# Two-layer graph network, one core: the scale and weight preparation moves from the sorting stage into the first layer, and GpSimd makes the f16 identity

## The chip, the cores and the metric

The program runs on one core of one Trainium2 chip. The metric is the device time of one execution in microseconds (us), the median of several runs. The engines are TensorE (PE; its weight loads are PEld), VectorE (DVE), ScalarE (ACT), GpSimd (POOL) and SyncE (SP), which here issues most of the DMAs.

## The reference

Two residual layers on a graph of 3125 nodes with 128 features and 50000 directed edges (`src`, `dst`):

```
h = max(layernorm(x), 0)
x = x + segment_sum(h[src], dst) @ W0.T + b0                  # first layer
h = tanh(max(layernorm(x), 0) @ W_in + b_in)                  # second layer
for 12 steps:
    agg  = segment_sum(h[src], dst) / max(degree, 1)
    diff = tanh(gelu(agg @ W1 + b1) @ W2 + b2)
    h    = h + (diff - relu(clearance) * h) * 0.5
x = x + h
```

## The kernel before, in words

The edge list becomes a dense 3200 x 3136 matrix of edge counts, `adj` (f16, in SBUF), and every `segment_sum` is a matrix product with it (L867). The program has three blocks, and each engine runs its own written-out list of instructions in each; semaphores alone set the order between engines.

**First block (0 to about 303 us): sorting and building `adj`.** Two counting sorts put the edges into buckets. Each sort goes the same way: one-hot tiles and `values` on DVE (L409 and L518, L423), `counts` on PE (L586 with the triangular matrix `tri`, L592 with the f16 identity `eye`), ACT copies the counts (L325, `p_basec` and `q_basec`), `own_counts` on DVE (L440, L435), `ranks` on PE (L600), ACT copies these (L331), `row_one_hots` on DVE (L448) and `place_rows` on PE (L615). An overflow flag follows (PE L652, DVE L554). Then 25 rounds build `adj`: two one-hots on DVE (L564, L566), products on PE (L668), copies on ACT (L389).

**Second block** is a fallback that is skipped unless the flag is set.

**Third block (from 304.6 us): the layers.** The 25 node tiles are cut into 7 chunks of 4 or 3 tiles (`NCH`, `TILES`). For each chunk `c` of the first layer PE aggregates (50 matmuls of L867); after the third tile of the next chunk it multiplies by `w0t` (`product`, L879). DVE runs `residual(c)` (L1042 copies the sums out of PSUM, scaled, into `agg`, which `product` reads; L1048 and on add and reduce), then `add_bias(c-1)` (L1060), `inverse_root(c)` (L1066 to L1071) and `first_halves(c-1)` (L1076, L1078). ACT does the normalisation and the first `tanh`. The 12 steps follow.

In f16 products a float32 operand is split in two f16 halves, scaled by powers of two. Three groups of small DVE instructions work these scales out, all of them in the first block:

- `w_max` (L461 to L463, chained by `s_wm`): the largest magnitudes of W1, b1 and W2 on each partition. SP sends them through DRAM (`w_max_scratch`) to all partitions, `w_max_all`.
- the scales of the 12 steps, from `clearance` (L474 to L486): `decay`, `bound`, `unscale`, `scale`. Twenty instructions, each waiting for the one before (`link`).
- the scales of the weights and the halves of W1 and W2 (L538 to L551): 14 instructions chained in the same way, after `s_wmall`.

They read W1 and W2, which SP loads at the start with the other weights. DVE's first work is a cast of the f32 identity (made by GpSimd, `s_const`) into `ident_f16` (L397), and later it copies the transposed W0 out of PSUM (`w0t`, L455).

Of the kernel before, what the change touches and what calls it, by code (L numbers as in the profile page):

```python
# [5 lines left out]
ALU = mybir.AluOpType  # L6
# [42 lines left out]
def graph_layers_kernel(nc, x, src, dst, W0, b0, W_in, b_in, W1, b1, W2, b2, clearance, out):  # L49
# [39 lines left out]
    with ExitStack() as ctx:  # L89
# [81 lines left out]
        w1_f32 = in_work(HID)  # L171
        w2_flat = in_work(HID)
        w2_f32 = w2_flat.rearrange("p (h d) -> p h d", h=2)
        w_max_all = in_work(P * 3)
        w0_f32 = in_work(D)
        ln_squares = in_work(4 * D).rearrange("p (b d) -> p b d", d=D)
        ln_sum, ln_neg_mean, ln_sq, ln_var, ln_root, ln_inv, ln_tmp, ln_shift = (in_work(KT) for _ in range(8))
        zeros = in_work(CH, F16)
        a16, rank1, rank2 = in_work(C1, F16), in_work(C1, F16), in_work(C2, F16)
# [18 lines left out]
        tab_low, tab_mid = (in_rdeg(KT * CLASSES, F16) for _ in range(2))  # L198
        mid_oh = [region[:, 0:CLASSES * WC // 2].bitcast(F16) for region in (work, state)]
# [9 lines left out]
        def edge_rows(dram, tile):  # L209
# [22 lines left out]
            sem("s_hi0"), sem("s_lo0"), sem("s_cn"))  # L232
        s_wm, s_wmout, s_wmall = sem("s_wm"), sem("s_wmout"), sem("s_wmall")
# [3 lines left out]
        N_WLOADS = 9  # L237
# [24 lines left out]
        with nc.Block() as block:  # L262
            @block.sync
            def _(sp):
# [6 lines left out]
                sp.dma_start(w1_f32, W1).then_inc(s_w, 16)  # L271
                sp.dma_start(w2_f32, W2.rearrange("(h p) n -> p h n", p=P)).then_inc(s_w, 16)
# [11 lines left out]
                sp.wait_ge(s_wm, 7)  # L284
                with nc.allow_non_contiguous_dma("three words a partition"):
                    sp.dma_start(w_max_dram.rearrange("(p c) -> p c", c=3), w_max[:, 6:9]).then_inc(s_wmout, 16)
                sp.wait_ge(s_wmout, 16)
                sp.dma_start(w_max_all, w_max_dram.rearrange("(a n) -> a n", a=1).broadcast_to([P, 3 * P]))\
                    .then_inc(s_wmall, 16)

            @block.gpsimd
            def _(pool):
# [11 lines left out]
                pool.affine_select(out=tri, in_=tri, compare_op=ALU.is_ge, fill=0.0, base=-1,  # L304
                                   pattern=[[1, P]], channel_multiplier=-1).then_inc(s_tri, 1)
# [6 lines left out]
            def _(act):  # L312
# [80 lines left out]
            def _(dve):  # L393
                link = Chain(dve, s_cd)
                dve.wait_ge(s_edges, 16 * N_EDGES)
                dve.wait_ge(s_const, 1)
                nc.vector.tensor_copy(ident_f16[:, :], ident[:, :]).then_inc(s_id, 1)  # L397
# [56 lines left out]
                dve.wait_ge(s_w0t, 1)  # L454
                nc.vector.tensor_copy(w0t, ps[7][:, 0:D]).then_inc(s_w0t, 1)  # L455


                small = Chain(dve, s_wm)
                dve.wait_ge(s_w, 16 * N_WLOADS)
                for i, w in enumerate((w1_f32, b1_col[:, :], w2_flat)):  # L460
                    small(nc.vector.tensor_reduce(w_max[:, i:i + 1], w, AX.X, ALU.max))  # L461
                    small(nc.vector.tensor_reduce(w_max[:, 3 + i:4 + i], w, AX.X, ALU.min))
                small(nc.vector.scalar_tensor_tensor(w_max[:, 6:9], w_max[:, 3:6], -1.0, w_max[:, 0:3],  # L463
                                                     ALU.mult, ALU.max))
# [719 lines left out]
```

## Time and the profile before

| | us |
|---|---|
| median of 3 runs (lowest, highest) | 1435.79 (1435.78, 1436.09) |
| the profiled execution | 1436.3 |
| its span, first to last instruction | 1434.6 |
| PE busy in the span | 1276.7 (89%) |
| DVE busy | 906.9 (63%) |
| ACT busy | 325.2 (23%) |
| POOL busy | 7.0 |

The span leaves 1.7 us of the execution's own time outside it. The busy shares are means over stages of different kinds: the first 303 us are sorting and building, the rest are the layers.

### The profile page before, as it was taken

The numbers are of one execution on the slowest core, as the hardware profiler recorded it, in microseconds if no ns is written. First come the engines' busy times: TensorE is split into PE (matmuls) and PEld (weight loads), VectorE is DVE, ScalarE is ACT, GpSimd is POOL, SyncE is SP. The second block draws the span as 40 slices with busy tenths as digits, with TensorE's granted clock in tenths as the row PEclk, the third lists the DMA queues.
The fourth block names the chain that finished last, engine by engine and source line by source line (L and its number), as shares of the span: only waits on it lengthen the run. The fifth ranks groups of instructions, "written<-read, shape, count | busy, mean of one in ns | idle before, by whom it ended". The sixth has DMA issues, their size and how long they took to land.

```text
span 1434.6 us, 21632 instructions
## 1 busy us (share of the span) xinstructions
PE 1276.7 (89%) x9386; PEld 737.3 (51%) x9386; DVE 906.9 (63%) x1300; ACT 325.2 (23%) x697; POOL 7.0 (0%) x16
## 2 busy tenths in 40 slices
PE   3656647789999999999999999999999999999995
PEld 2523545555545555555555555555555555555553
DVE  7999999954445556565555555556564555555554
ACT  0500338845511111111111111111111111111111
POOL 1000000000000000000000000000000000000000
PEclk9668979999999999999999999999999999999998
DMA  4000000011000000000000000000000000000100
GB/s 118 8 0 0 1 2 1 1 67 40 34 1 1 0 1 1 1 1 1 1 1 1 0 1 1 1 1 0 1 1 1 1 0 1 1 1 1 46 21 25
DMA packets 11916, 13.94 MB, mean 10 GB/s; under 512 B 1997, under 2 KB 10414, under 8 KB 11438
## 3 DMA queue, kind: packets, MB, share of 16 engines
q1 hardware_dynamic: 10484, 11.98, 2.7%
q8 instruction: 74, 1.21, 0.3%
q10 hardware_dynamic: 1338, 0.59, 0.1%
q14 instruction: 20, 0.16, 0.0%
HBM read 7.67 MB, written 4.89 MB: 9 GB/s over the span
## 4 chain that ended last, share of the span: by engine, by line
PE 66%; DVE 9%; ACT 2%; issue 1%; DVEq 0%
PE psum L867 52%; PE psum L925 7%; PE psum L915 6%; DVE work L1131 1%; DVE work L1124 1%; DVE state L1133 1%; ACT work L1024 1%; DVE work L1119 1%; DVE parts L1140 1%; DVE work L1116 1%; DVE parts L1142 1%; DVE agg L1100 0%; DVE work L1106 0%; PE psum L879 0%; PE psum L894 0%
## 5 line engine op out<-in xcount | busy, mean ns | idle before, releaser
L867 PE MATMUL psum<-adj,parts 128*128 128x512 f16 (+2 forms) x4550 | 895.0, 353 | 20.5 <-DVE parts L1142 14.4
L867 PEld LDWEIGHTS psum<-adj,parts 128*128 128x128 f16 x4550 | 441.1, 98 | 422.1 <-DVE parts L1142 19.8
L1100 DVE TENSOR_TENSOR agg<-psum,rdeg 128x512 f32<-128x512 f32 (+2 forms) x84 | 52.4, 624 | 287.7 <-PE psum L867 287.7
L1024 ACT ACTIVATE work<-work 128x512 f32<-128x512 f32 (+1 forms) x84 | 49.0, 584 | 713.4 <-DVE work L1124 713.4
L1019 ACT ACTIVATE work<-psum,b_col,gelu_scale 128x512 f32<-128x512 f32 (+2 forms) x168 | 112.1, 717 | 154.6 <-PE psum L915 154.6
L925 PE MATMUL psum<-w_half,work 128*128 128x128 f16 x1800 | 115.3, 220 | 9.1 <-DVE work L1119 7.5
L925 PEld LDWEIGHTS psum<-w_half,work 128*128 128x128 f16 x1800 | 106.3, 98 | 32.2 <-issue 22.1
L1119 DVE SCALAR_TENSOR_TENSOR work<-work,mlp_scale 128x512 f16<-128x512 f32 (+2 forms) x168 | 115.1, 685 | 6.0
L915 PE MATMUL psum<-work,w_half 128*128 128x512 f16 (+2 forms) x504 | 109.4, 353 | 2.7 <-DVE work L1106 1.8
L1116 DVE TENSOR_SCALAR work<-work,mlp_scale 128x512 f16<-128x512 f32 (+2 forms) x168 | 75.4, 449 | 41.6 <-ACT work L1019 41.6
L1131 DVE SCALAR_TENSOR_TENSOR work<-state,decay,work 128x512 f32<-128x512 f32 (+1 forms) x84 | 58.4, 695 | 54.7 <-ACT work L1024 54.7
L389 ACT ACTIVATE adj<-psum 128x490 f16<-128x490 f32 (+1 forms) x175 | 79.7, 565 | 28.2 <-PE psum L668 28.1
L1124 DVE SCALAR_TENSOR_TENSOR work<-psum,out_unscale,rows 128x512 f32<-128x512 f32 (+1 forms) x84 | 57.9, 689 | 44.1 <-PE psum L925 44.1
L448 DVE TENSOR_TENSOR adj<-work,agg 128x6656 f16<-128x6656 f16 x21 | 74.5, 3618 | 2.2 <-PE psum L615 1.3
L915 PEld LDWEIGHTS psum<-work,w_half 128*128 128x128 f16 x504 | 45.4, 98 | 58.9 <-DVE work L1106 20.3
L615 PE MATMUL psum<-adj 128*128 128x64 f16 (+1 forms) x1066 | 39.6, 201 | 29.0 <-DVE adj L448 29.0
L656 PE MATMUL psum<-adj,agg 128*128 128x448 f16 x175 | 61.7, 359 | 0.0
L586 PE MATMUL psum<-adj,agg 128*128 128x448 f16 (+3 forms) x168 | 34.6, 372 | 28.8 <-DVE adj L518 16.0
L1142 DVE SCALAR_TENSOR_TENSOR parts<-state,scale,parts 128x512 f16<-128x512 f32 (+1 forms) x77 | 53.5, 694 | 2.7
L1133 DVE SCALAR_TENSOR_TENSOR state<-work,state 128x512 f32<-128x512 f32 (+1 forms) x84 | 53.3, 634 | 2.9
L1106 DVE TENSOR_TENSOR work<-agg,work 128x512 f16<-128x512 f32 (+2 forms) x84 | 52.6, 626 | 2.9
L668 PE MATMUL psum<-work,rdeg 128*128 128x98 f16 x416 | 34.3, 214 | 21.6 <-DVE work L566 11.3
(157 smaller groups left out, 703.7 us busy)
## 6 DMA issues: line engine op xcount, KB each, us to landing
x_scratch<-parts SPq DMA_DIRECT2D x1, 1600.0 KB, 6.0
parts<-x_scratch SPq DMA_DIRECT2D x1, 1600.0 KB, 7.0
rdeg<-rdeg_scratch SPq DMA_DIRECT2D x1, 1568.0 KB, 7.5
work<-x_scratch SPq DMA_DIRECT2D x4, 256.0 KB, 2.7
x_scratch<-work SPq DMA_DIRECT2D x4, 256.0 KB, 2.0
work<-x_scratch SPq DMA_DIRECT2D x3, 192.0 KB, 2.5
x_scratch<-work SPq DMA_DIRECT2D x3, 192.0 KB, 1.8
work<-in_L_gnn_W SPq DMA_DIRECT2D x2, 128.0 KB, 2.5
```

The lines of the kernel that those rows point to most:

```text
L389: nc.scalar.activation(adj[:, k * NP + lo:k * NP + hi], ps[j][:, 0:hi - lo], ACT.Copy)\
L448: nc.vector.tensor_tensor(pairs(ring[i % len(ring)], P), over_places(rank[:, i * u:(i + 1) * u], P), iota_over(u // 2, P), ALU.is_equal).t ...
L867: last = nc.tensor.matmul(bank_of(n)[:, 0:width(c)], parts[:, at:at + D], adj[:, k * NP + cols(c).start:k * NP + cols(c).stop], start=(k = ...
L915: last = nc.tensor.matmul(HIDB[half][:, 0:width(c)], w1_half[hw][:, half * P:(half + 1) * P], agg_half[ha][:, 0:width(c)], start=(i == 0), ...
L925: last = nc.tensor.matmul(OUTB[:, a * D:(a + 1) * D], hid_half[half][ha][:, a * P:(a + 1) * P], w2_half[hw][:, half, :], start=(half == 0 ...
L1019: nc.scalar.activation(hid[half][:, 0:width(c)], HIDB[half][:, 0:width(c)], ACT.Gelu, bias=b1_col[:, half:half + 1], scale=gelu_scale[:, t ...
L1116: nc.vector.tensor_scalar(hi[:, 0:w], hid[half][:, 0:w], mlp_scale[:, 1:2], None, ALU.mult)\
L1119: nc.vector.scalar_tensor_tensor(lo[:, 0:w], hid[half][:, 0:w], mlp_scale[:, 1:2], hi[:, 0:w], ALU.mult, ALU.subtract).then_inc(t_hlo, 1)
L1124: nc.vector.scalar_tensor_tensor(by_tile(diff[:, 0:nodes(c)], c), by_tile(OUTB[:, 0:nodes(c)], c), out_unscale[:, :], row_over(b2_row, c), ...
L1131: nc.vector.scalar_tensor_tensor(d, s, decay[:, 1:2], d, ALU.mult, ALU.add).then_inc(t_cs, 1)
L1133: nc.vector.scalar_tensor_tensor(s, d, DT, s, ALU.mult, ALU.add).then_inc(t_state, 1)
L1142: nc.vector.scalar_tensor_tensor(lo, by_tile(s, c), scale[:, t + 1:t + 2], hi, ALU.mult, ALU.subtract)\
```

## The change

- The three groups of small DVE instructions leave the first block. `weights_max` and `step_scales` now stand in DVE's list of the third block behind the reciprocal of the degrees (L1084) and ahead of chunk 0; `weights_scaled` stands at the end of the turn of chunk 1, ahead of `residual(2)`.
- W1 and W2 are loaded later: SP waits for the last step of `own_counts` of the second sort (`q_prod`) and puts them into the upper end of `state`. The round trip of `w_max` through DRAM moves on SP from the first block to the third, behind the copy of `rdeg` and ahead of the store of chunk 0. `first_state(4)` on ACT waits until the weights are scaled, since `w_max_all` shares its place in `state`.
- DVE's cast of the identity goes: GpSimd fills and selects `ident_f16` itself, one memset and one affine select more, in the order `tri`, f16 identity, f32 identity. PE no longer waits for all of these at its start, but for each where it is first read.
- The copy of `w0t` moves from DVE to ACT, behind the copies of the first counts.

```
@@ sync, first block
-                sp.dma_start(w1_f32, W1).then_inc(s_w, 16)
-                sp.dma_start(w2_f32, W2.rearrange("(h p) n -> p h n", p=P)).then_inc(s_w, 16)
...
-                sp.wait_ge(s_wm, 7)
...
+                sp.wait_ge(q_prod, STEPS_2)
+                sp.dma_start(w1_f32, W1).then_inc(s_w12, 16)
+                sp.dma_start(w2_f32, W2.rearrange("(h p) n -> p h n", p=P)).then_inc(s_w12, 16)
@@ gpsimd, first block
+                pool.memset(tri, 1.0).then_inc(s_id, 1)
                 pool.memset(ident[:, :], 0.0).then_inc(s_id, 1)
-                pool.memset(tri, 1.0).then_inc(s_id, 1)
-                pool.wait_ge(s_id, 2)
+                pool.memset(ident_f16[:, :], 0.0).then_inc(s_id, 1)
+                pool.wait_ge(s_id, 3)
...
+                pool.affine_select(out=ident_f16[:, :], in_=ident_f16[:, :], compare_op=ALU.not_equal, fill=1.0, base=0,
+                                   pattern=[[-1, P]], channel_multiplier=1).then_inc(s_eye, 1)
@@ scalar, first block
                 copy_base(BASE1, PAIR1, KT, v1[0], p_base, p_basec)
+                act.wait_ge(s_w0t, 1)
+                nc.scalar.activation(w0t, ps[7][:, 0:D], ACT.Copy).then_inc(s_w0t, 1)
@@ vector, first block
                 dve.wait_ge(s_edges, 16 * N_EDGES)
-                dve.wait_ge(s_const, 1)
-                nc.vector.tensor_copy(ident_f16[:, :], ident[:, :]).then_inc(s_id, 1)
...
-                nc.vector.tensor_copy(w0t, ps[7][:, 0:D]).then_inc(s_w0t, 1)
...
@@ tensor, first block
                 pe.wait_ge(s_tri, 1)
-                pe.wait_ge(s_zero, 3)
-                pe.wait_ge(s_id, 3)
@@ sync, third block, chunk 0
+                        sp.wait_ge(s_wm, 7)
...
+                        sp.wait_ge(s_wmout, 16)
...
                     sp.wait_ge(u_x1, c + 1)
@@ scalar, third block
+                    if c == 4:
...
+                        act.wait_ge(s_wm, 21)
@@ vector, third block
                 nc.vector.reciprocal(rdeg_rows, rdeg_rows).then_inc(s_rdeg, 1)
+                weights_max()
+                step_scales()
                 for c in range(NCH):
                     residual(c)
...
                     if c >= 1:
                         first_halves(c - 1)
+                    if c == 1:
+                        weights_scaled()
```

The bodies of `weights_max`, `step_scales` and `weights_scaled` are the old instructions, word for word, but for the wait on `s_w12` at the head of the first.

DVE's list in the first block, behind `values` of the first sort. Before, with the copy of `w0t` and the seven instructions of `w_max` ahead of `own_counts` (L440):

```order
L423 TENSOR_TENSOR adj<-adj,rdeg 128x5200 x2
L455 COPY rows<-psum 128x128 [waits s_w0t]
L461 TENSOR_REDUCE w_max<-work 128x1 [waits s_w]
L462 TENSOR_REDUCE w_max<-work 128x1 [waits s_wm]
L461 TENSOR_REDUCE w_max<-b_col 128x1 [waits s_wm]
L462 TENSOR_REDUCE w_max<-b_col 128x1 [waits s_wm]
L461 TENSOR_REDUCE w_max<-work 128x1 [waits s_wm]
L462 TENSOR_REDUCE w_max<-work 128x1 [waits s_wm]
L463 SCALAR_TENSOR_TENSOR w_max<-w_max 128x3 [waits s_wm]
L440 TENSOR_TENSOR rdeg<-rdeg,adj 128x1300 [waits p_basec,s_wm]
```

The same place of the change:

```order
L422 TENSOR_TENSOR adj<-adj,rdeg 128x5200 x2
L439 TENSOR_TENSOR rdeg<-rdeg,adj 128x1300 [waits p_basec]
L439 TENSOR_TENSOR rdeg<-rdeg,adj 128x1300 [waits p_v]
L434 TENSOR_TENSOR adj<-adj,rdeg 128x1300 [waits p_v]
L439 TENSOR_TENSOR rdeg<-rdeg,adj 128x1300 [waits p_v]
```

The eight instructions are gone from here; `own_counts` follows `values` at once.

DVE's list at the start of the third block, before, from the reciprocal of the degrees to `residual(0)`:

```order
L1082 TENSOR_SCALAR rdeg<-psum 7x448
L1084 RECIPROCAL rdeg<-rdeg 7x448 [waits s_degmax]
L1042 TENSOR_SCALAR agg<-psum 128x512 [waits u_agg]
L1048 TENSOR_TENSOR work<-psum,work 128x512 [waits u_xin,u_y]
L1050 TENSOR_TENSOR work<-work,rows 128x512 [waits u_add]
```

The change at the same place, from the last instruction of `weights_max` (which follows the reciprocal) to `residual(0)`:

```order
L1053 SCALAR_TENSOR_TENSOR w_max<-w_max 128x3 [waits s_wm]
L1058 TENSOR_SCALAR decay<-decay 128x1 [waits s_wm]
L1059 TENSOR_SCALAR stat<-decay 128x1 [waits u_cf]
L1060 TENSOR_SCALAR stat<-stat 128x1 [waits u_cf]
L1061 TENSOR_TENSOR stat<-stat 128x1 [waits u_cf]
L1062 MEMSET bound 128x1 [waits u_cf]
L1064 TENSOR_SCALAR bound<-bound,stat 128x1 [waits u_cf] x12
L1067 TENSOR_SCALAR unscale<-bound 128x13 [waits u_cf]
L1069 TENSOR_SCALAR unscale<-unscale 128x13 [waits u_cf]
L1070 RECIPROCAL scale<-unscale 128x13 [waits u_cf]
L1007 TENSOR_SCALAR agg<-psum 128x512 [waits u_agg,u_cf]
```

Twenty-seven small instructions now stand between the reciprocal and the copy that `product(0)` reads.

DVE's list between the halves of chunk 0 (`first_halves(0)`) and `residual(2)`, before:

```order
L1071 TENSOR_TENSOR stat<-stat 128x3 [waits u_cf]
L1076 TENSOR_SCALAR parts<-state,scale 128x4x128 [waits u_st]
L1078 SCALAR_TENSOR_TENSOR parts<-state,scale,parts 128x4x128 [waits u_hi]
L1042 TENSOR_SCALAR agg<-psum 128x512 [waits u_y,u_agg]
L1048 TENSOR_TENSOR work<-psum,work 128x512 [waits u_x1out,u_ln,u_xin,u_y]
```

The change at the same place; `weights_scaled` has 14 rows here, and its last six are shown:

```order
L1084 TENSOR_SCALAR gelu_scale<-unscale,mlp_unscale 128x12 [waits s_wm]
L1085 TENSOR_TENSOR out_unscale<-mlp_unscale 128x1 [waits s_wm]
L1087 TENSOR_SCALAR w_half<-state,mlp_scale 128x256 [waits s_wm]
L1088 SCALAR_TENSOR_TENSOR w_half<-state,mlp_scale,w_half 128x256 [waits s_wm]
L1087 TENSOR_SCALAR w_half<-state,mlp_scale 128x256 [waits s_wm]
L1088 SCALAR_TENSOR_TENSOR w_half<-state,mlp_scale,w_half 128x256 [waits s_wm]
L1007 TENSOR_SCALAR agg<-psum 128x512 [waits u_y,u_agg,s_wm]
```

The copy for `product(2)` now stands behind them.

## Rows read from the trace of the kernel before

**Rows 1.** DVE's waits, 8 to 304 us: total, times, longest.

```profile
DVE adj L448 <- PE psum L615: 1.3, 1, 1.3
DVE parts L564 <- PE psum L668: 1.2, 1, 1.2
DVE adj L448 <- ACT work L331: 1.0, 1, 1.0
```

**Rows 2.** Windows, first layer: mean clock, busy PE, PEld, DVE, ACT, POOL, clock.

```profile
316.00:404.00 88.00, 82.79 (x475) 49.11 (x473) 38.31 (x99) 46.43 (x115) 0.00 (x0) 0.98 0.11 35
```

**Rows 3.** Timeline, program's start: start, duration, engine, line, [idle before <- releaser].

```profile
2.45 0.63 SPq L268 DMA_DIRECT2D state<-in_dst  x2
...
6.98 0.86 DVE L397 CAST ident_f<-ident 128x128 f16<-128x128 f32 x1 [6.98 <-POOL ident L302]
...
7.12 0.93 DVE L402 TENSOR_SCALAR state<-state 128x416 int32<-128x416 int32 x1
...
7.56 0.20 POOL L309 MEMSET agg<- 128x128 f16 x1
...
15.78 0.38 DVE L413 TENSOR_SCALAR state<-state 128x416 int32<-128x416 int32 x1
```

**Rows 4.** DMA issues up to 40 us: transfer, count, KB, us to landing.

```profile
work<-w_max_scratch SPq DMA_DIRECT2D x1, 192.0 KB, 3.8
...
work<-in_L_gnn_W SPq DMA_DIRECT2D x1, 64.0 KB, 2.2
```

**Rows 5.** Timeline, between `values` and `own_counts` of the first sort.

```profile
26.81 0.42 ACT L325 ACTIVATE rdeg<-psum 128x300 f16<-128x300 f32 x1 [2.60 <-PE psum L592]
...
29.38 0.28 DVE L455 COPY rows<-psum 128x128 f32<-128x128 f32 x1
...
31.96 1.71 DVE L440 TENSOR_TENSOR rdeg<-rdeg,adj 128x1300 f16<-128x1300 f16 x2
```

**Rows 6.** Timeline, between the sorts.

```profile
72.76 2.35 PE L615 MATMUL psum<-adj 128*128 128x50 f16 x52 [1.19 <-DVE adj L448]
73.12 0.14 DVE L474 TENSOR_SCALAR decay<-decay 128x1 f32<-128x1 f32 x1
...
77.67 0.31 DVE L490 RECIPROCAL work<-work 128x25 f32<-128x25 f32 x1
...
80.43 0.97 DVE L506 CAST rdeg<-psum 128x225 f16<-128x225 f32 x3
```

**Rows 7.** Timeline, after the second sort.

```profile
191.33 0.68 DVE L538 TENSOR_REDUCE w_max<-work 128x3 f32<-128x384 f32 x1
...
191.82 0.17 PE L652 MATMUL psum<-agg 128*128 128x1 f16 x1
...
195.78 0.16 DVE L554 CAST overflow<-psum 128x1 int32<-128x1 f32 x1
```

**Rows 8.** Timeline, start of the first layer on DVE.

```profile
305.27 2.94 DVE L1084 RECIPROCAL rdeg<-rdeg 7x448 f32<-7x448 f32 x1
...
315.60 0.69 DVE L1042 TENSOR_SCALAR agg<-psum 128x512 f32<-128x512 f32 x1 [7.39 <-PE psum L867]
```

**Rows 9.** Timeline, `residual(2)` and `product(2)`.

```profile
333.64 0.75 DVE L1078 SCALAR_TENSOR_TENSOR parts<-state,scale,parts 128x512 f16<-128x512 f32 x1
337.48 0.69 DVE L1042 TENSOR_SCALAR agg<-psum 128x512 f32<-128x512 f32 x1 [3.09 <-PE psum L867]
338.25 1.13 PE L879 MATMUL psum<-rows,agg 128*128 128x128 f32 x8
```

**Rows 10.** Timeline, counts of the second sort into `own_counts`.

```profile
118.28 0.49 ACT L325 ACTIVATE state<-psum 128x384 f16<-128x384 f32 x1 [5.79 <-PE psum L592]
...
119.35 2.08 DVE L440 TENSOR_TENSOR state<-state,adj 128x1664 f16<-128x1664 f16 x2
```

**Rows 11.** Windows, counts of the second sort; the clock stands third from the end.

```profile
97.00:98.00 1.00, 1.00 (x4) 0.44 (x3) 1.00 (x1) 0.00 (x0) 0.00 (x0) 0.50 0.00 0
...
101.00:102.00 1.00, 1.00 (x8) 0.61 (x7) 1.00 (x1) 0.00 (x0) 0.00 (x0) 1.00 0.06 16
```

More of the change, by code:

```diff
@@ L236, in graph_layers_kernel @@
         N_XLOADS = sum(len(p) for p in PIECES)
-        N_WLOADS = 9
+        N_WLOADS = 7
         N_EDGES = 4
@@ L452, in _ @@
                 values(tile_oh, tile_val, C1, KT, (a16, b16), p_val)
-                dve.wait_ge(s_w0t, 1)
-                nc.vector.tensor_copy(w0t, ps[7][:, 0:D]).then_inc(s_w0t, 1)
[L458 to L464, printed above, removed]
                 own_counts(tile_oh, STEPS_1, V1N, v1, p_basec, p_v, p_prod)
@@ L1079, in first_halves, with weights_max @@
                                                    ALU.mult, ALU.subtract).then_inc(u_lo, 1)
+                small = Chain(dve, s_wm)
+                def weights_max():
+                    dve.wait_ge(s_w12, 32)
+                    for i, w in enumerate((w1_f32, b1_col[:, :], w2_flat)):
+                        small(nc.vector.tensor_reduce(w_max[:, i:i + 1], w, AX.X, ALU.max))
+                        small(nc.vector.tensor_reduce(w_max[:, 3 + i:4 + i], w, AX.X, ALU.min))
+                    small(nc.vector.scalar_tensor_tensor(w_max[:, 6:9], w_max[:, 3:6], -1.0, w_max[:, 0:3],
+                                                         ALU.mult, ALU.max))
@@ new lines, in step_scales @@
+                def step_scales():
+                    link(nc.vector.tensor_scalar(decay[:, 1:2], decay[:, 0:1], 0.0, -1.0, ALU.max, ALU.mult))
+                    link(nc.vector.tensor_scalar(stat[:, 0, 0:1], decay[:, 1:2], DT, 1.0, ALU.mult, ALU.add))
+                    link(nc.vector.tensor_scalar(stat[:, 0, 1:2], stat[:, 0, 0:1], -1.0, None, ALU.mult))
+                    link(nc.vector.tensor_tensor(stat[:, 0, 0:1], stat[:, 0, 0:1], stat[:, 0, 1:2], ALU.max))
+                    link(nc.vector.memset(bound[:, 0:1], 1.0))
+                    for t in range(STEPS):
+                        link(nc.vector.tensor_scalar(bound[:, t + 1:t + 2], bound[:, t:t + 1], stat[:, 0, 0:1], DT,
+                                                     ALU.mult, ALU.add))
+                    link(nc.vector.tensor_scalar(unscale[:, :].bitcast(I32), bound[:, :].bitcast(I32), 0x7F800000, None,
+                                                 ALU.bitwise_and))
+                    link(nc.vector.tensor_scalar(unscale[:, :], unscale[:, :], 2.0 ** -14, None, ALU.mult))
+                    link(nc.vector.reciprocal(scale[:, :], unscale[:, :]))
@@ new lines, in weights_scaled @@
+                def weights_scaled():
+                    dve.wait_ge(s_wmall, 16)
+                    small(nc.vector.tensor_reduce(w_max[:, 0:3], w_max_all.rearrange("p (q c) -> p c q", c=3), AX.X, ALU.max))
+                    small(nc.vector.tensor_reduce(w_max[:, 3:4], bound[:, :], AX.X, ALU.max))
+                    small(nc.vector.tensor_scalar(w_max[:, 4:5], w_max[:, 3:4], w_max[:, 0:1], float(D), ALU.mult, ALU.mult))
+                    small(nc.vector.tensor_tensor(w_max[:, 1:2], w_max[:, 1:2], w_max[:, 4:5], ALU.add))
+                    small(nc.vector.tensor_scalar(w_max[:, 0:3], w_max[:, 0:3], 2.0 ** -40, None, ALU.max))
+                    small(nc.vector.tensor_scalar(mlp_unscale[:, :].bitcast(I32), w_max[:, 0:3].bitcast(I32), 0x7F800000,
+                                                  None, ALU.bitwise_and))
+                    small(nc.vector.tensor_scalar(mlp_unscale[:, :], mlp_unscale[:, :], 2.0 ** -14, None, ALU.mult))
+                    small(nc.vector.reciprocal(mlp_scale[:, :], mlp_unscale[:, :]))
+                    small(nc.vector.tensor_scalar(gelu_scale[:, :], unscale[:, 0:STEPS], mlp_unscale[:, 0:1], None, ALU.mult))
+                    small(nc.vector.tensor_tensor(out_unscale[:, :], mlp_unscale[:, 1:2], mlp_unscale[:, 2:3], ALU.mult))
+                    for w, half, c in ((w1_f32, [v[:, :] for v in w1_half], 0), (w2_f32, [v[:, :, :] for v in w2_half], 2)):
+                        small(nc.vector.tensor_scalar(half[0], w, mlp_scale[:, c:c + 1], None, ALU.mult))
+                        small(nc.vector.scalar_tensor_tensor(half[1], w, mlp_scale[:, c:c + 1], half[0],
+                                                             ALU.mult, ALU.subtract))
```

54 lines of the change are left out of this document (14 added, 40 removed).

## The prediction, made before the changed kernel ran

> **What bounds the kernel now.** The change touches two stages, so the first question is which engine sets the pace in each. In the sorting and building stage the view to read is the list of DVE's waits from 8 to 304 us: it has three entries, 1.3, 1.2 and 1.0 us [rows 1]. An engine that waits 3.5 us in 296 sets that stage's length, and every microsecond that leaves DVE's list there should come off the time, unless another engine is close behind. In the layers the view is the table of windows: from 316 to 404 us PE is busy for 82.79 of 88 us and DVE for 38.31 [rows 2]. There PE sets the pace and DVE has pauses. So the change takes work from the engine that bounds one stage and gives it to the same engine in a stage where it is not the bound. What has to be worked out is how much comes off in the first and how much of it fits into the pauses of the second.
>
> **Part by part.** *The start of DVE.* DVE's first instruction starts at 6.98, released by GpSimd's identity; L402 follows and ends at 7.12 + 0.93 = 8.05 [rows 3]. The same operation in the same shape takes 0.38 later (L413) [rows 3]: L402 and the cast both ended only when GpSimd's list was nearly through, at 7.56 + 0.20 = 7.76 [rows 3]. Without the cast DVE waits for the edges alone. When they land is not in the trace; the last of their issues ends at 2.45 + 0.63 = 3.08 [rows 3], and a weight load takes 2.2 from issue to landing [rows 4], so about 5.3 as an estimate. If DVE is not held up then, L402 ends at 5.7 and all behind it comes 2.35 earlier. If it is held up to the end of GpSimd's list, it loses: the list gets two instructions more, at some 0.20 each as in the last row of it, and ends at 8.16; L402 would end 0.29 behind that as before, at 8.45, 0.4 later than now. I take 0.5 earlier, nearer to the bad end, since the rows show DVE held up across several GpSimd instructions, but with a list that now has longer to find a gap in.
>
> The Trainium skill ("SBUF — State Buffer", section "Who interferes with whom") states the cause: casts and `tensor_scalar` in VectorE's two-port modes and any GpSimd instruction take the same pair of ports, one instruction at a time, and the other blocks fully. The trace agrees: 0.93 for L402 beside GpSimd's list, 0.38 for the same shape after it [rows 3]. By that rule alone this term would be the loss of 0.4, and the sum 9.1 instead of 10.0.
>
> *Between `values` and `own_counts`.* L455 starts at 29.38, L440 at 31.96 [rows 5]: the eight instructions between are 2.58 us of DVE's time. `own_counts` also needs ACT's last copy of the counts; it ends at 26.81 + 0.42 = 27.23, 2.1 before L455 [rows 5], and moves up with the start. Gain 2.58. ACT's new copy of `w0t` falls behind that copy, and ACT has nothing to do then until `ranks`.
>
> *Between the sorts.* L474 starts at 73.12, L490 at 77.67 [rows 6]: 20 chained instructions, 4.55 us. Who is late next? L506 reads PE's last sums, which end at 72.76 + 2.35 = 75.11; L506 starts at 80.43 now and would start at 75.88 on the same scale [rows 6], so PE is still 0.8 ahead. Gain 4.55.
>
> *After the second sort.* L538 starts at 191.33 and L554, behind the 14 instructions, at 195.78 [rows 7]. L554 needs PE's flag, which ends at 191.82 + 0.17 = 191.99 [rows 7]; with the usual few hundredths L554 starts at 192.05. Of 4.45 us 3.73 come off, the rest turns into the wait for PE.
>
> *The layers take the work back.* `weights_max` and `step_scales` start when the reciprocal ends, 305.27 + 2.94 = 308.21. They need (31.96 - 29.38 less 0.20 for the copy) 2.38 [rows 5] and 4.55 [rows 6], so they end at 315.14; `residual(0)` starts at 315.60 because it waits for PE until then, 7.39 us of pause [rows 8]. They fit with 0.46 to spare: cost 0, and what hides them is PE's first 50 products. If each took a tenth longer, PE would wait 0.2. `weights_scaled` starts behind L1078, at 333.64 + 0.75 = 334.39, and takes 195.78 - 191.33 = 4.45 [rows 7], to 338.84. `residual(2)` starts at 337.48 [rows 9], so its pause of 3.09 is too short by 1.36; with neighbours overlapping by some hundredths, 1.34. Behind the late L1042 waits `product(2)` on PE, which starts at 338.25, when L1042 (337.48 + 0.69 = 338.17) has just ended [rows 9]. PE, the bound here, waits for all of it, and nothing later gives it back, since the rest of the layer follows from PE. Cost 1.34, between 0.9 and 2.0 as the small instructions come out.
>
> *Edits costed at nothing.* SP's round trip of `w_max` starts at about 310.6, behind the copy of `rdeg`; the broadcast took 3.8 at the start [rows 4], and even with as much for the store and twice as much for the queue ahead it lands by 326, 8 before `weights_scaled`. Behind it on SP stands the store of chunk 0, which may leave a microsecond or two later; its next reader is `residual(1)`, several microseconds on. The later load of W1 and W2 starts before L554 (195.78) and is read after 308.21, over 110 us on [rows 7, 8]. The new wait of ACT stands two chunks behind its release. PE's split waits fall behind GpSimd's list, which ends at about 8.2, while PE's first operand is made after L402 and three more.
>
> **The sum.** 0.5 + 2.58 + 4.55 + 3.73 - 1.34 = 10.0 us. The profiled execution took 1436.3 (span 1434.6 and 1.7 around it), which gives 1426.3. That execution is 0.5 above the median 1435.8, so I predict **1425.8** for the median, 0.7% less. A measurement tells some 0.2% here, 2.9 us, from no change.
>
> **The rivals.** *Blocked start.* GpSimd's longer list holds DVE up to its end. For it: L402 at 0.93 [rows 3]. The Trainium skill's section named above speaks for it too. Against: GpSimd's list has a wait of its own (`s_id`) between its memsets and its selects, in which DVE can get in. Time 1425.8 + 0.9 = 1426.7. Its opposite, DVE free at 5.3, gives 1425.8 - 1.85 = 1423.9; against it stands the same row.
>
> *PE comes out late in the second sort.* There `own_counts` starts at 119.35 and the copy it needs ends at 118.28 + 0.49 = 118.77 [rows 10]: 0.58 to spare. PE's granted clock in this stretch changes between its two levels: at 97 us it is 0.50 (1.2 GHz) and PE issues 4 products in a microsecond, at 101 it is 1.00 (2.4 GHz) and it issues 8 [rows 11]. The change brings PE's work earlier and shortens its pause before; if the low clock lasts a few microseconds longer, DVE waits up to 2. Time up to 1427.8.
>
> *The same mechanism at full size is the case that ends slower.* From 101 us to ACT's copy at 118.28 PE has 17.3 us of products at the high clock [rows 10, 11]; at half the rate they would take 17.3 more. Less the 0.58 to spare, 16.7 us would go to DVE's wait, and the time would be 1442.5. It turns the result from about 13.5 us on (10.0 gained, 2.9 to be told, 0.6 to spare), that is when the low clock lasts for nearly four fifths of the stretch. For it: the clock was low at 97 although PE was working. Against it: four microseconds on it was high again [rows 11].
>
> *Moved, not saved.* The 11.4 us of the three groups (2.38 + 4.55 + 4.45) could all land on PE's path, if DVE's pauses in the layer were needed for something that the trace doesn't name, or `weights_scaled` had to wait for the round trip. The gain of 11.36 and the cost would cancel: 1435.8, no change. Against it: the pauses of 7.39 and 3.09 are put down to PE's products [rows 8, 9].
>
> **How the numbers follow.** The forecast 0.45; blocked start 0.20; free start 0.15; PE late by up to 2 us 0.12; moved, not saved 0.05; the low clock throughout 0.03. The first four are faster, 0.92; the fifth is the same, 0.05; the last is slower, 0.03. The range takes in the first four with the spread of the layer's cost and half a microsecond on either side where two of them meet: 1422.9 to 1428.4; it leaves out the last two, and some of the tails.
>
> **What would show it.** In the trace of the changed kernel the instruction that was L402 ends before 8; `own_counts` of the first sort stands right behind `values`; the reciprocal that was L490 follows the reduction of the ranks; the overflow cast starts some 0.6 behind the flag's operand; the third block starts 11 us earlier, near 293.2. In the layer DVE's wait before `residual(0)` is down to half a microsecond, there is none before `residual(2)`, and PE's first matmul of `product(2)` has a new wait of 1.3 on DVE. The prediction is wrong if the third block starts less than 9 us earlier (then the start, or the clock in the counts), or if PE's waits in the first layer grow by more than 2 us (then the cover in the layer was misread).

## The result, and the profile after

The changed kernel takes 1424.23 us (median of 4 runs, 1423.94 to 1425.83); the kernel before took 1435.94 on the same chip (4 runs, 1435.78 to 1436.43). The ratio is 0.9919, with a 95% interval of 0.9907 to 0.9931: 11.7 us faster, where 10.0 were forecast and 1425.8 predicted. The profiled execution took 1423.94, its span 1422.2, so it is 12.4 shorter than the profiled execution of before.

Where the time came from is read by following DVE down its list and noting how much earlier each mark starts than in the kernel before. The first mark is the start. Timeline of the changed kernel, 4 to 9 us; columns as in [rows 3], to which this answers:

```profile
4.62 1.51 POOL L293 IOTA agg<- 128x256 f16 x1
...
5.29 1.07 DVE L401 TENSOR_SCALAR state<-state 128x416 int32<-128x416 int32 x1 [5.29 <-DMA state<-in_dst]
...
6.08 0.42 POOL L295 MEMSET agg<- 128x128 f16 x1
6.39 0.59 DVE L402 SCALAR_TENSOR_TENSOR state<-state 128x416 f32<-128x416 int32 x1
...
7.02 0.38 DVE L403 TENSOR_SCALAR state<-state 128x416 f32<-128x416 f32 x1
7.10 0.44 POOL L301 TENSOR_SCALAR_AFFINE_SELECT ident_f<-ident_f 128x128 f16<-128x128 f16 x1
7.43 0.38 DVE L404 TENSOR_SCALAR rdeg<-state 128x416 f16<-128x416 f32 x1
...
7.90 2.87 DVE L408 TENSOR_TENSOR adj<-rdeg,agg 128x5200 f16<-128x5200 f16 x1
7.94 0.52 POOL L307 MEMSET work<- 128x512 f16 x1
8.40 0.20 POOL L308 MEMSET agg<- 128x128 f16 x1
```

L401 is the instruction that was L402. It starts when the edges land, at 5.29, stands through GpSimd's numbering (which ends at 4.62 + 1.51 = 6.13), and is done 0.23 behind that, at 6.36. GpSimd's list goes on to 8.60, and DVE does three more instructions meanwhile. The first one-hot (L408, which was L409) starts at 7.90; before it was 9.60:

```profile
9.60 2.87 DVE L409 TENSOR_TENSOR adj<-rdeg,agg 128x5200 f16<-128x5200 f16 x1
```

The following marks, from timelines of DVE in the changed kernel at the places of [rows 5 to 9]:

```profile
27.68 1.70 DVE L439 TENSOR_TENSOR rdeg<-rdeg,adj 128x1300 f16<-128x1300 f16 x2
...
68.83 0.30 DVE L462 RECIPROCAL work<-work 128x25 f32<-128x25 f32 x1
...
183.42 0.16 DVE L509 CAST overflow<-psum 128x1 int32<-128x1 f32 x1 [0.85 <-PE psum L608]
...
291.24 0.61 DVE L1092 TENSOR_SCALAR rdeg<-psum 7x448 f32<-7x448 f32 x1 [6.53 <-PEq L648]
291.88 2.94 DVE L1094 RECIPROCAL rdeg<-rdeg 7x448 f32<-7x448 f32 x1
302.30 0.69 DVE L1007 TENSOR_SCALAR agg<-psum 128x512 f32<-128x512 f32 x1 [0.69 <-PE psum L829]
...
325.45 0.69 DVE L1007 TENSOR_SCALAR agg<-psum 128x512 f32<-128x512 f32 x1
...
391.19 0.69 DVE L1114 TENSOR_TENSOR agg<-psum,rdeg 128x512 f32<-128x512 f32 x1 [2.97 <-PE psum L829]
```

Two of these marks in the kernel before, the start of the third block and the mean of the first step:

```profile
304.62 0.61 DVE L1082 TENSOR_SCALAR rdeg<-psum 7x448 f32<-7x448 f32 x1 [6.21 <-PEq L692]
...
403.82 0.69 DVE L1100 TENSOR_TENSOR agg<-psum,rdeg 128x512 f32<-128x512 f32 x1 [3.57 <-PE psum L867]
```

And PE at `product(2)`, with the wait on DVE that [rows 9] did not have:

```profile
326.19 1.16 PE L841 MATMUL psum<-rows,agg 128*128 128x128 f32 x8 [1.08 <-DVE agg L1007]
```

| mark on DVE | before | after | earlier by | step of the prediction | forecast | measured |
|---|---|---|---|---|---|---|
| first one-hot | 9.60 | 7.90 | 1.70 | start | 0.5 | 1.70 |
| `own_counts`, first sort | 31.96 | 27.68 | 4.28 | between `values` and `own_counts` | 2.58 | 2.58 |
| reciprocal between the sorts | 77.67 | 68.83 | 8.84 | between the sorts | 4.55 | 4.56 |
| overflow cast | 195.78 | 183.42 | 12.36 | after the second sort | 3.73 | 3.52 |
| third block | 304.62 | 291.24 | 13.38 | none | 0 | 1.02 |
| `residual(2)` | 337.48 | 325.45 | 12.03 | the layers take back | -1.34 | -1.35 |
| first step's mean | 403.82 | 391.19 | 12.63 | none | 0 | 0.60 |
| end of the span | 1434.6 | 1422.2 | 12.4 | none | 0 | -0.2 |

Four of the terms stand as forecast to 0.2 us. Three things were missed: the start was worth 1.2 more, 1.0 appeared in the building rounds, where the change touches nothing, and 0.6 ahead of the first step. The list of DVE's waits from 8 to 304 us shows the second: DVE's wait of 1.2 for PE from [rows 1], in the building rounds, is not in it, while the other two of [rows 1] are.

```profile
DVE rdeg L1092 <- PEq L648: 6.5, 1, 6.5
DVE adj L447 <- PE psum L569: 1.3, 1, 1.3
DVE adj L447 <- ACT work L330: 1.0, 1, 1.0
DVE overflow L509 <- PE psum L608: 0.9, 1, 0.9
DVE agg L1007 <- PE psum L829: 0.7, 1, 0.7
```

In windows of both kernels the granted clock, third from the end, goes with that wait. Before, DVE's fourth round waited until 212.43 for PE's products of the second, since the one-hots have two places that take turns:

```profile
212.43 2.29 DVE L564 TENSOR_TENSOR parts<-rdeg,agg 128x4096 f16<-128x4096 f16 x1 [1.25 <-PE psum L668]
```

The windows:

```profile
208.00:210.00 2.00, 2.00 (x17) 1.44 (x16) 2.00 (x2) 1.60 (x3) 0.00 (x0) 0.50 0.03 8
210.00:212.00 2.00, 2.00 (x17) 1.32 (x15) 1.18 (x1) 1.47 (x4) 0.00 (x0) 0.50 0.00 0
212.00:214.00 2.00, 2.00 (x25) 1.50 (x24) 1.57 (x1) 1.60 (x4) 0.00 (x0) 0.79 0.00 0
```

After, at the same rounds:

```profile
192.00:194.00 2.00, 1.92 (x24) 1.70 (x21) 2.00 (x2) 2.00 (x6) 0.00 (x0) 0.50 0.00 0
194.00:196.00 2.00, 0.99 (x16) 0.84 (x17) 2.00 (x2) 1.47 (x5) 0.00 (x0) 0.85 0.00 0
196.00:198.00 2.00, 1.98 (x28) 1.31 (x24) 2.00 (x2) 2.00 (x6) 0.00 (x0) 1.00 0.04 8
```

Before, PE came out of its pause at 203.52 and stayed at the low level until about 212.9; after, it came out at 191.15 and was at the high one from about 194.6. In the first case PE is busy for all of 208 to 212 and DVE idles; in the second DVE is busy throughout. The products themselves show it: one of 128x448 takes 0.57 at the low level and 0.35 at the high one, and the second round's products took 5.0 before (207.38 to 212.39) and 2.8 after (195.01 to 197.79). Of the 1.25 won, 0.32 is lost at the change of blocks, where DVE's wait for PE's sequencer is 6.53 instead of 6.21.

### The profile page after: what moved, and what is told of

Read it like the earlier page. It is cut to its first block, busy times and chain, and to the rows that moved or that the text cites. A ratio compares the mean times of both kernels' runs of the same rounds, so it can differ in the third digit from the quotient of the medians.

```text
span 1422.2 us, 21632 instructions
## 1 busy us (share of the span) xinstructions
PE 1278.9 (90%) x9386; PEld 740.7 (52%) x9386; DVE 906.2 (64%) x1298; ACT 324.5 (23%) x698; POOL 7.9 (1%) x18
## 4 chain that ended last, share of the span: by engine, by line
PE 67%; DVE 9%; ACT 2%; issue 1%; DVEq 0%
PE psum L829 52%; PE psum L887 8%; PE psum L877 6%; DVE work L1145 1%; DVE work L1138 1%; DVE state L1147 1%; ACT work L989 1%; DVE work L1133 1%; DVE parts L1154 1%; DVE work L1130 1%; DVE parts L1156 1%; DVE agg L1114 0%; DVE work L1120 0%; PE psum L841 0%; PE psum L856 0%
## 5 line engine op out<-in xcount | busy, mean ns | idle before, releaser
L569 PE MATMUL psum<-adj 128*128 128x64 f16 (+1 forms) x1066 | 45.2, 212 | 23.4 <-DVE adj L447 23.4
L569 PEld LDWEIGHTS psum<-adj 128*128 128x128 f16 x1066 | 42.6, 112 | 26.1 <-DVE adj L447 25.9
```

The lines of the kernel that those rows point to most:

```text
L569: nc.tensor.matmul(ps[b][:, o * 2 * n:(o + 1) * 2 * n].rearrange("p (v n) -> p v n", v=2), pairs(ring[i % len(ring)], P)[:, pair, :, t], v ...
```

## The experiments

The theory: DVE's list sets the first 290 us, what left it came off at full size, the pauses of DVE in the first layer cover what was put there as far as they go, and the microsecond in the building rounds is PE's clock. Rivals stand with each run. The runs were made on three chips; the kernel before, run beside them on each, took 1436.1 (median of 15 runs), 1436.2 (16) and 1435.8 (9). Ratios are to these.

**The start alone.** The kernel before with the part of the change that makes the identity: GpSimd fills and selects it, DVE's cast and PE's early waits are gone.

```
@@ gpsimd and vector, first block
+                pool.memset(ident_f16[:, :], 0.0).then_inc(s_id, 1)
...
+                pool.affine_select(out=ident_f16[:, :], in_=ident_f16[:, :], compare_op=ALU.not_equal, fill=1.0, base=0,
+                                   pattern=[[-1, P]], channel_multiplier=1).then_inc(s_eye, 1)
...
-                nc.vector.tensor_copy(ident_f16[:, :], ident[:, :]).then_inc(s_id, 1)
```

> The kernel before with one part of the change alone: GpSimd makes the f16 identity, DVE's cast and PE's early waits are gone. My theory (DVE's list sets the first block, and DVE gets the shared ports between two GpSimd instructions): the first one-hot starts near 7.9 us instead of 9.6, the third block 1.7 us earlier than before, time 1434.2. DVE's wait of 1.2 us in the rounds that build the matrix stays, because PE's pause ahead of them (11.3 us) is as long as before. Rival A (DVE shut out until GpSimd's list ends): the first one-hot starts at 9.5 or later, time 1435.8. Rival B (the clock of PE in those rounds hangs on when they start, not on PE's pause): the wait of 1.2 us changes here too.

Measured 1434.61 (1433.75 to 1434.73, 10 runs), ratio 0.9988 (0.9979 to 0.9998). The first one-hot starts at 7.90, 1.70 earlier, as in the changed kernel. Its first row on DVE:

```profile
5.42 0.94 DVE L404 TENSOR_SCALAR state<-state 128x416 int32<-128x416 int32 x1 [5.42 <-DMA state<-in_dst]
```

It asks 0.13 later than in the changed kernel and ends at the same 6.36: its end is set by GpSimd. In the profiled execution the third block starts 2.24 earlier, 302.38; the other 0.54 are in the building rounds, where the wait is 0.7 here. That goes against the expectation, which had the 1.2 stay, and is what rival B named. At the end of the span 1.7 are left.

**GpSimd's numbering first.** The changed kernel with GpSimd's numbering (`iota`) ahead of two of its clearing instructions:

```
+                pool.iota(pairs(iota2, P)[:, 0, :, :], [[1, P], [0, 2]], base=0, channel_multiplier=0,
+                          allow_small_or_imprecise_dtypes=True).then_inc(s_iota, 1)
                 pool.memset(parts[:, 0:PW].bitcast(F32), 0.0).then_inc(s_fill, 1)
                 pool.memset(one_column, 0.0).then_inc(s_fill, 1)
-                pool.iota(pairs(iota2, P)[:, 0, :, :], [[1, P], [0, 2]], base=0, channel_multiplier=0,
-                          allow_small_or_imprecise_dtypes=True).then_inc(s_iota, 1)
```

> The changed kernel with the two largest GpSimd instructions at the start in the other order, the numbering (1.51 us) ahead of the clearing of parts. Theory: DVE is let in behind the GpSimd instruction that runs when it asks, and not behind the whole list; it asks at 5.29, so its first instruction ends about 0.2 us behind the end of whichever instruction then runs, at about 6.1 instead of 6.36, and the first one-hot starts some 0.3 earlier, at 7.6. Rival, DVE is held up until GpSimd has done a fixed share of its list: no change of the first one-hot beyond 0.1, 7.90.

One run, 1425.03. Timeline of its start:

```profile
3.12 2.77 POOL L293 MEMSET parts<- 128x3200 f32 x1
...
5.20 0.92 DVE L401 TENSOR_SCALAR state<-state 128x416 int32<-128x416 int32 x1 [5.20 <-DMA state<-in_dst]
...
7.66 2.87 DVE L408 TENSOR_TENSOR adj<-rdeg,agg 128x5200 f16<-128x5200 f16 x1
7.67 3.01 POOL L303 TENSOR_SCALAR_AFFINE_SELECT ident<-ident 128x128 f32<-128x128 f32 x1
```

The clearing ends at 5.89 now, and L401 0.23 behind it, at 6.12: the same 0.23 as behind the numbering. The one-hot starts 0.24 earlier. So here DVE is held up by the one GpSimd instruction that runs when it asks, not by the list. The other nine executions in which the edges are DVE's first work say the same: DVE asks between 5.07 and 5.42, while the numbering runs, and is done at 6.35 or 6.36 in each. The last row shows the same hold-up from the other side: a select of GpSimd that took 0.46 in the changed kernel (there it came ahead of the one-hot) takes 3.01 behind it.

**The step scales back between the sorts.** The changed kernel with the twenty instructions moved back:

```
+                dve.wait_ge(s_w, 16 * N_WLOADS)
+                link(nc.vector.tensor_scalar(decay[:, 1:2], decay[:, 0:1], 0.0, -1.0, ALU.max, ALU.mult))
...
+                link(nc.vector.reciprocal(scale[:, :], unscale[:, :]))
                 newton = Chain(dve, s_cn)
...
-                step_scales()
```

> The changed kernel with one part undone: the 20 chained instructions of the step scales go back between the sorts on DVE. My theory (in the layer they lay in DVE's pause and cost nothing, between the sorts they lie on the path): 4.55 us slower than the changed kernel, near 1428.8, and DVE's wait before the first copy of the layer grows from 0.7 to 5.2 us. Rival (the work costs as much in the layer as between the sorts): same time as the changed kernel, 1424.2.

Measured 1428.29 (1428.13 to 1430.44, 4 runs), ratio 0.9951 (0.9936 to 0.9966): 4.1 above the changed kernel. In its timeline the reciprocal starts 4.56 later and DVE's pause in the layer is back:

```profile
73.39 0.31 DVE L477 RECIPROCAL work<-work 128x25 f32<-128x25 f32 x1
...
295.47 0.61 DVE L1091 TENSOR_SCALAR rdeg<-psum 7x448 f32<-7x448 f32 x1 [6.22 <-PEq L663]
...
306.53 0.69 DVE L1022 TENSOR_SCALAR agg<-psum 128x512 f32<-128x512 f32 x1 [5.25 <-PE psum L844]
```

`residual(0)` starts 11.06 behind the third block, as in the changed kernel (302.30 - 291.24), with a pause of 5.25 instead of 0.69. The group is worth its full 4.55 up to the overflow cast (187.97 against 183.42) and costs nothing in the layer; at the third block 4.23 of it are left, since the wait at the change of blocks is 6.22 here and 6.53 in the changed kernel.

**The step scales twice.** The changed kernel with the group done two times in the layer:

```
                 step_scales()
+                step_scales()
```

> The changed kernel with the twenty instructions of the step scales done twice in the layer; the second pass writes the same values again, so nothing is left out. Theory: DVE's pause before the first residual(0) is the only cover, and 0.69 us of it are left, so 4.55 - 0.69 = 3.86 us reach PE: the copy of residual(0) starts 3.86 later behind the third block's start, without a wait, product(0) on PE waits about 3.9 on DVE, and the time is 1424.1 + 3.9 = 1428.0. Rival 1, the pauses of the layer are elastic and take it all: 1424.1. Rival 2, the pass is not covered at all, in the changed kernel either: 1424.1 + 4.55 = 1428.7, with the wait of 0.69 still there.

Measured 1432.34 (1428.46 to 1432.83, 5 runs), ratio 0.9969 (0.9956 to 0.9982): the wait is as forecast, the time is not. PE's timeline:

```profile
308.82 1.84 PE L841 MATMUL psum<-rows,agg 128*128 128x128 f32 x8 [3.80 <-DVE agg L1007]
```

The wait of 3.80 settles it against both rivals: 0.69 of cover was left, and no more. But a pause of PE costs more than its length. Windows of the same execution:

```profile
308.00:310.00 2.00, 1.18 (x6) 1.18 (x7) 0.74 (x2) 0.00 (x0) 0.00 (x0) 0.78 0.45 81
310.00:312.00 2.00, 2.00 (x9) 1.16 (x8) 1.26 (x2) 0.00 (x0) 0.00 (x0) 0.50 0.00 0
312.00:314.00 2.00, 2.00 (x12) 1.17 (x11) 0.98 (x3) 0.92 (x5) 0.00 (x0) 0.87 0.48 150
```

PE, idle until 308.8, gets the low clock from about 309.1 to 312.5; `product(0)` takes 1.84 where it took 1.16 in the changed kernel, and 9 matmuls go into two microseconds where 13 to 15 went. Counted from the third block's start (293.11 here), `residual(0)` is 3.91 later than in the changed kernel, `residual(2)` 5.57, and the first step 6.41. Another 1.87 were lost before the third block, in waits for PE at the flag (1.83 instead of 0.85) and in the building rounds (0.8 instead of none), and 0.4 more lie outside the span. The fastest of the five runs, 1428.46, is near the forecast; it was not profiled.

**The halves later.** The changed kernel with the four instructions of the weight halves, 1.8 us, at the end of the turn of chunk 3:

```
+                def weights_halved():
                     for w, half, c in ((w1_f32, [v[:, :] for v in w1_half], 0), (w2_f32, [v[:, :, :] for v in w2_half], 2)):
...
                     if c == 1:
                         weights_scaled()
+                    if c == 3:
+                        weights_halved()
```

> The changed kernel with the last four of the 14 instructions of the weight scales (the halves of W1 and W2, 1.8 us) moved from the turn of chunk 1 to the end of the turn of chunk 3, so that each piece fits into a pause of DVE (2.6 us in 3.1, 1.8 in 2.6). My theory (the only price of the move was that 4.45 us did not fit into 3.1): PE's new wait of 1.1 us before the third product of the layer goes, the layers are 1.35 us shorter than in the changed kernel, time near 1422.9. Rival (the 1.35 us is something else that starts later in the layer, such as the DMA round trip): the layers stay as long, 1424.2.

Measured 1424.24 (1423.10 to 1425.16, 5 runs), ratio 0.9916 (0.9903 to 0.9930): by its time the rival, by its trace the theory as far as `residual(2)`. That comes 32.99 behind the third block instead of 34.21, and PE's longest wait for DVE ahead of a `product` falls from 1.1 to 0.2, so the DMA round trip was not the price. In PE's waits of 305 to 392 us:

```profile
PE psum L841 <- DVE agg L1007: 0.2, 1, 0.2
```

But of these 1.22 (34.21 - 32.99) only 0.34 are left at the first step (99.61 behind the third block instead of 99.95); PE's clock took the rest, as is shown below. And the profiled execution lost 1.56 ahead of the third block, 0.97 of it at the flag: PE's last products of the second sort ran at the low clock, and with them the flag was late (in the changed kernel these 50 took 1.67):

```profile
181.47 2.85 PE L569 MATMUL psum<-adj 128*128 128x64 f16 x50 [0.69 <-DVE adj L447]
```

**The halves later and the flag's cast behind a subtraction.** The kernel above with two lines of DVE's list exchanged, so that DVE has work while PE makes the flag:

```
-                dve.wait_ge(s_flagsum, 1)
-                nc.vector.tensor_copy(overflow[:, :], ps[FLAGB][:, 0:1]).then_inc(s_flagc, 1)
                 dve.wait_ge(s_hi0, 1)
                 nc.vector.tensor_tensor(ln_parts[:, :, 1, :], x_all, ln_parts[:, :, 0, :], ALU.subtract).then_inc(s_lo0, 1)
+                dve.wait_ge(s_flagsum, 1)
+                nc.vector.tensor_copy(overflow[:, :], ps[FLAGB][:, 0:1]).then_inc(s_flagc, 1)
```

> The changed kernel with the four instructions of the weight halves at the end of the turn of chunk 3 instead of chunk 1, and the cast of the overflow flag on DVE behind the subtraction that follows it. Theory: in the first, 1.2 us no longer reach PE in the layer; in the second, DVE no longer waits 0.85 to 1.8 us for PE's flag, so the third block starts about 0.85 earlier than in the changed kernel, near 290.4, and the first step about 2.0 earlier, near 389.2: 1422.1. Rival, PE's clock takes these gains back in the building rounds or at the start of the steps, as it did with the halves alone: 1423 to 1424.

Measured 1423.73 (1423.57 to 1423.89, 5 runs), ratio 0.9916 (0.9903 to 0.9930): the rival, at both places. The first one-hot of the building rounds starts at 185.99, 1.02 earlier than in the changed kernel, and the third block at 291.17, only 0.07 earlier. The wait has changed its place:

```profile
DVE parts L519 <- PE psum L624: 0.8, 1, 0.8
```

The clock stayed at 0.50 until about 198.0 here, against 194.6 in the changed kernel. The first step starts at 390.79, where 389.2 was expected.

**Products of zeros on PE in its pause**, in three kernels: 52 in the kernel before, 32 in the changed one, 26 in the last one. They add zeros to the degrees.

```
                 nc.tensor.matmul(DEG, eye, zeros[:, 0:WJ], start=True, stop=False)
+                for _ in range(52):
+                    nc.tensor.matmul(DEG, eye, zeros[:, 0:WJ], start=False, stop=False)
```

> The kernel before with 52 products of zeros on PE between its flag and the building rounds; they add zero to the degrees, so nothing is left out. Theory: in the kernel before DVE waits 1.2 us for PE in the building rounds because PE comes back at the low clock (granted 0.5) from its pause after the second sort; with PE kept at work the clock stays high there, the wait is gone, the third block starts about 1.0 earlier than 304.6, and the time is about 1435.0, against 1436.1. Rival, the wait hangs on ACT's copies or on the length of the rounds and not on the clock: the wait of 1.2 stays, 1436.1.

> The changed kernel with 32 products of zeros on PE between its flag and the building rounds; they add zero to the degrees. Theory: the microsecond that the changed kernel won in the building rounds is the one that the extra products won in the kernel before (its third block came 1.36 earlier and its wait of 1.2 went); in the changed kernel that wait is gone already, so the third block starts where it did, 291.2, within 0.2, and the time is 1424.1, within 0.5. Rival, the two are different things and add up: third block near 290 and 1423.

> The kernel with the halves at chunk 3 and the flag's cast moved, with 26 products of zeros on PE in the same place. Theory: without them 0.85 won at the flag came back as a wait of 0.8 in the building rounds, because PE was still at the low clock there; with them the wait is gone, the third block starts 0.8 earlier, at 290.4, and the time is 1423.7 - 0.8 = 1422.9. Rival, PE falls to the low clock beside the extra products as well and they end late: the wait stays or grows, 1423.7 or more.

In the kernel before: 1435.61 (1434.45 to 1436.43, 10 runs), ratio 0.9998 (0.9989 to 1.0007), the profiled one 1434.88. In its trace the wait for L668 is gone and the third block starts at 303.26, 1.36 earlier, where the theory had 1.0; the medians show half a microsecond of it, which is not told from nothing. The low stretch of this execution lies ahead of the rounds, from 188.6 to 195.0. A window of it at the rounds that waited before:

```profile
208.00:210.00 2.00, 2.00 (x32) 1.54 (x29) 2.00 (x2) 2.00 (x5) 0.00 (x0) 1.00 0.00 0
```

In the changed kernel: 1425.02 (1424.30 to 1426.16, 5 runs), third block at 291.23, within 0.01 of the changed kernel's. There was no wait left to win, and the two gains are one. The time is 0.8 above the changed kernel's median, outside the 0.5 of the expectation; but the span of the profiled execution, 1422.4, is no longer than the changed kernel's (1422.2 and 1422.4), and 2.6 of its time lie outside the span instead of 1.7. What takes them is open.

In the last kernel: 1423.82 (1423.58 to 1424.05, 5 runs), third block at 291.30. The theory's 0.8 didn't come:

```profile
DVE parts L519 <- PE psum L626: 1.0, 1, 1.0
```

The clock was high beside the extra products and in most of the first round, and was at 0.50 only then, from about 191.5 to 198.3. Keeping PE at work in its pause moved the low stretch and did not remove it.

**The changed kernel again.**

> The changed kernel itself once more, beside the others on the same chip, to see how far its time and the clock of PE in the matrix rounds repeat. Both theories: 1424.2 within 1 us; if the low clock of PE comes at other places, up to 1.6 us more, as in one of its runs so far.

Measured 1424.10 (1424.08 to 1427.16, 5 runs), ratio 0.9922 (0.9909 to 0.9936), with the third block at 291.23. Four runs agree to 0.1; one is 3.1 longer, more than the 1.6 that the expectation allowed.

## Why the prediction was right

**What bounds the kernel.** Right. What left DVE's list in the first block came off at full size (2.58, 4.56), and putting 4.55 back cost 4.56 there and nothing in the layer.

**After the second sort.** 3.52 came off instead of 3.73; the wait for the flag that the prediction named is there, 0.85. The 0.2 are the hand-over: the cast starts 0.27 behind the end of PE's flag (183.15), where the prediction took 0.06.

**The layers take it back.** 1.35 measured, 1.34 forecast; DVE's wait ahead of `residual(0)` is 0.69, there is none ahead of `residual(2)`, and PE waits 1.08 for `product(2)`. The run with the scales done twice shows that this cover was nearly used up, the run with the halves later that the 1.2 at `residual(2)` came from the length of `weights_scaled`.

**The start.** This step failed in its size, 1.70 against 0.5. The edges landed at 5.29, as estimated. I read the 0.93 of [rows 3] as DVE shut out to the end of GpSimd's list and took a value near that end for the new start too. The two runs on the start show another thing there: DVE ends 0.23 behind the one instruction that runs when it asks, the numbering or the clearing. The blocked start is refuted; the free one, 2.35, wasn't reached either, since the numbering runs until 6.13. The Trainium skill ("SBUF — State Buffer", section "Who interferes with whom") says that the engine which issues first holds the shared ports for one whole instruction and the other blocks for that time. The trace agrees in both directions: 1.07 for L401 behind the numbering, 3.01 for GpSimd's select behind the one-hot. My reading of that section as a loss of 0.4 left out that it speaks of one instruction and not of a list.

Two places do not fit so simple an account. In the kernel before, the cast L397 asks at 6.98, while a select runs to 7.11, and ends at 7.84 [rows 3], 0.22 behind a clearing that began after it had asked:

```profile
6.82 0.29 POOL L304 TENSOR_SCALAR_AFFINE_SELECT agg<-agg 128x128 f16<-128x128 f16 x1
...
7.09 0.53 POOL L308 MEMSET work<- 128x512 f16 x1
```

So there DVE was held up over more than one GpSimd instruction, as the prediction read it. And in the changed kernel L403 asks at 7.02, while a select runs to 7.15, and takes its usual 0.38. When the lock passes to the engine that waits stays open.

**The building rounds.** A missing term. [rows 1] list DVE's wait of 1.2 for PE in these rounds, and the prediction left it where it was. It goes with the low clock, in every execution profiled without extra products (the moments from the first product of the rounds and from windows of 1 us or less):

| kernel | PE back at work | clock back | low between | DVE's wait |
|---|---|---|---|---|
| before | 203.52 | 212.9 | 9.3 | 1.25 |
| flag's cast moved | 190.13 | 198.0 | 7.9 | 0.8 |
| scales twice | 192.13 | 199.9 | 7.8 | 0.8 |
| the start alone | 201.82 | 209.4 | 7.6 | 0.7 |
| halves later | 192.12 | 199.2 | 7.1 | 0.5 |
| numbering first | 191.98 | 195.4 | 3.4 | none |
| changed kernel | 191.15 | 194.6 | 3.4 | none |
| changed kernel again | 191.15 | 194.4 | 3.2 | none |
| scales put back | 195.71 | 198.9 | 3.2 | none |

With the extra products in the kernel before and in the changed one the clock was high in all of the rounds, and there was no wait; in the last kernel it fell within them, and there was. So the microsecond is PE's clock. What sets how long the low level lasts stays open: the length of PE's pause doesn't, since the shortest wait of PE ahead of the rounds (6.8 us, the flag's cast moved) goes with a long low stretch. The single runs 1.6 to 3 us above the rest may have the same cause; none of them was profiled.

**The first step.** A second missing term, 0.6, and again PE's clock. Ahead of the first step PE comes back from a pause of 2.75 in every kernel, to 20 products of which the first mean needs a part. PE in the kernel before, the changed one and the one with the halves later, and the first microsecond behind its return in each:

```profile
400.31 5.54 PE L867 MATMUL psum<-adj,parts 128*128 128x512 f16 x20 [2.75 <-DVE parts L1078]
400.31:401.31 1.00, 0.99 (x3) 0.37 (x4) 0.00 (x0) 0.00 (x0) 0.00 (x0) 0.64 0.00 0
...
388.29 5.53 PE L829 MATMUL psum<-adj,parts 128*128 128x512 f16 x20 [2.76 <-DVE parts L1043]
388.29:389.29 1.00, 1.00 (x5) 0.53 (x6) 0.00 (x0) 0.00 (x0) 0.00 (x0) 0.93 0.00 0
...
388.69 6.36 PE L829 MATMUL psum<-adj,parts 128*128 128x512 f16 x20 [2.75 <-DVE parts L1043]
388.69:389.69 1.00, 1.00 (x3) 0.42 (x4) 0.00 (x0) 0.00 (x0) 0.00 (x0) 0.50 0.00 0
```

The clock falls 0.3 behind PE's return in the kernel before, 0.9 behind it in the changed one, and had fallen already with the halves later; the first mean follows 3.51, 2.90 and 3.72 behind the return. The other nine executions keep to this order: 2.87 to 3.35 where the clock falls 0.9 to 0.4 behind the return, 3.72 or 3.73 in the four where it was low before. The 0.82 between 2.90 and 3.72 is what the halves later lost of their 1.2. What sets the moment of the fall is open.

**PE late in the counts of the second sort**, and with it the slow case: not seen. `own_counts` of the second sort starts at 110.49, 8.86 earlier, without a wait. *Moved, not saved*: refuted for the scales of the steps by the run that puts them back; the other two groups weren't put back, and for them the marks in the table speak.

The terms missed, 1.2 + 1.0 + 0.6, less the 0.2 each of the second sort and of the end, make 2.4, and the profiled gain is 12.4 against 10.0. The 1.0 and the 0.6 hang on where PE's clock is low in the two profiled executions. The prediction had no term for either, and that both came out as a gain was luck.

The best kernel of the study is the one with the halves later and the cast moved: its five runs (1423.57 to 1423.89) lie below all nine of the changed kernel (1423.94 to 1427.16), by 0.4 between the medians, on another chip, which is less than a measurement here tells for certain.

## What to carry to other kernels

A list of waits gives the engine that sets a stage, and then a chain of small instructions that leaves its list is worth its full length; what it costs elsewhere is its length less the pause in front of the instruction that the bound engine waits for. Here this sum gave 1.34 for the measured 1.35; where it left PE idle for 3.8, PE's clock added 1.7 to it. Where two engines lock each other out, look first at the one instruction that runs at the moment of asking: here it, and not the list behind it, gave the length of the hold-up at all ten starts that begin with the edges, while the cast of the kernel before was held up for longer. A wait in the list that follows a pause of PE is to be looked at with the granted clock beside it: any edit ahead of it may take it away or bring it back, so it belongs into the range.

## What the hardware showed that I had not expected

- A PE pause of 3.8 us in the first layer cost 5.6 by `residual(2)`: the clock was granted at 0.50 for some 3.4 us when PE was back at work.
- Extra products that filled PE's pause moved the low clock to a later place (191.5 to 198.3) in one kernel and left the building rounds at the high clock in two others.
- A GpSimd select of 128 x 128 f32 took 0.29 with DVE idle (L302 of the kernel before), 0.46 beside a `tensor_scalar` of DVE, and 3.01 behind a DVE comparison of two tiles (2.87); clearing instructions of GpSimd beside the same DVE instruction took their usual 0.10 to 0.52.
- The store of `w_max`, 1.5 KB, took 7.0 us to land, issued on SP's queue 0.84 behind the 1568 KB of `rdeg`, which took 7.6; it had 13 us to spare.
